# A graph attention layer: the edge loop of its second half replaced by blocks of the edge-count matrix

## Chip, cores and metric

The kernel runs on one core of one Trainium2 chip. The metric is the device time of one execution in microseconds; before the change the median of three runs was 6111.18 us (6110.32 to 6116.57).

## The reference

Four graph networks run one behind the other on 3125 nodes of 128 features and 50000 edges (sorted by target), each with a residual and a layer norm. The change lies in the last of them, two graph attention layers; the second of these has one head of 128 features:

```python
loops = jnp.arange(N)
src = concatenate([edge_index[0], loops]); dst = concatenate([edge_index[1], loops])
h1 = jax.nn.elu(gat_conv(x, src, dst, W1, att_src1, att_dst1, b1, N) + b1)     # 4 heads of 64
h2 = gat_conv(h1, src, dst, W2, att_src2, att_dst2, b2, N)                      # 1 head of 128
out = h2[:, 0, :] + b2

def gat_conv(x, src, dst, W, a_src, a_dst, b, n):
    h = (x @ W).reshape(-1, H, C)
    s_src = jnp.sum(h * a_src, -1); s_dst = jnp.sum(h * a_dst, -1)
    e = leaky_relu(s_src[src] + s_dst[dst], 0.2)
    m = segment_max(e, dst); w = exp(e - m[dst])
    alpha = w / segment_sum(w, dst)[dst]
    return segment_sum(alpha[:, :, None] * h[src], dst)
```

After it follows `x = layernorm(x + out)`. The score of an edge depends on its source and target node alone, so edges that join the same two nodes have the same weight.

## The kernel before, in words

Nodes are padded to 3200 and lie in 25 tiles of 128, a node's features along the free dimension of one partition. The kernel is a sequence of blocks; in each block every engine has its own list of instructions, and the next block begins when all have reached the end of this one. `Chain.link` makes the next VectorE instruction wait until the one given has finished.

An early stage counts the edges between all pairs of nodes into a matrix of 3200 x 3200 f32, and another writes its transpose, `adj_t` (row = source, column = target), to DRAM. The gated network ahead of the attention reads `adj_t` from there in each of its rounds.

`attention_network` (L2114) transposes X, calls `gat` (L2036) for the first layer, adds the bias and applies the ELU (L2136 to L2152: VectorE takes minimum and maximum with zero, ScalarE the exponential between), transposes the result into `h_t`, and calls `gat` again for the second layer. `gat` loads the two attention vectors (L2055), multiplies by the weights (`linear`, L722: for each node tile two products of 128 x 128 by 128 columns, four tiles in a chunk, emptied by ScalarE and VectorE in turn), forms the two node scores with VectorE operations over all 3200 columns (L2058 to L2067), and stores features and score as a table in DRAM. Then `attend_rows` (L832) loops over the edges in 416 tiles of 128, four to a group: GpSimd gathers the table rows of the sources (L1035), TensorE spreads target scores to the edges (L1088), the edges' scores run through a maximum by target (transposes, scans, L1100 to L1125), ScalarE takes the exponential (L1007), VectorE weighs the messages (L1312), TensorE sums them into target rows (L1135) and VectorE adds these to the accumulator (L1325). A last block of `gat` (L2081 to L2111) reads the features again, adds every node's edge to itself and divides. `attention_network` then loads the output bias (L2159), adds both to X (L2161 to L2164) and calls `layer_norm` (L781).

The scores' stages follow one another in order, so nothing of the second layer overlaps with the first or with the layer norm.

## Time and profile before

| | |
|---|---|
| median of the runs | 6111.18 us |
| profiled execution | 6107.36 us, of which the span from first to last instruction 6105.4 us |
| busy in the span | TensorE 4178.6 (68%), VectorE 3702.3 (61%), GpSimd 1744.8 (29%), ScalarE 1436.4 (24%) |
| mean granted TensorE clock | 0.737 of full speed |
| moved by DMA | 710.37 MB, 116 GB/s over the span |

The profile is of one execution. Times are microseconds unless marked ns. PE is TensorE's products, PEld its weight loads (beside PE), DVE is VectorE, ACT ScalarE, POOL GpSimd, SP SyncE (SPq its DMA issues). A product of f32 stands as two records, and so does its weight load. A busy time is the time in which at least one instruction of the group was recorded; the idle time behind it is put down to what ended it. A granted clock of 1.00 is 2.4 GHz and of 0.50 is 1.2 GHz; values between are means over a stretch.

### The profile page before, as it was taken

The numbers are of one execution on the slowest core, as the hardware profiler recorded it, in microseconds if no ns is written. First come the engines' busy times: TensorE is split into PE (matmuls) and PEld (weight loads), VectorE is DVE, ScalarE is ACT, GpSimd is POOL, SyncE is SP. The second block draws the span as 40 slices with busy tenths as digits, with TensorE's granted clock in tenths as the row PEclk, the third lists the DMA queues.
The fourth block names the chain that finished last, engine by engine and source line by source line (L and its number), as shares of the span: only waits on it lengthen the run. The fifth ranks groups of instructions, "written<-read, shape, count | busy, mean of one in ns | idle before, by whom it ended". The sixth has DMA issues, their size and how long they took to land. (4 is left out here: it accounts for less than half of the span.)

```text
span 6105.4 us, 93242 instructions
## 1 busy us (share of the span) xinstructions
PE 4178.6 (68%) x22251; PEld 2689.8 (44%) x22252; DVE 3702.3 (61%) x8334; ACT 1436.4 (24%) x3784; POOL 1744.8 (29%) x1773
## 2 busy tenths in 40 slices
PE   2686788876757776685666648498892777726774
PEld 1344333333335554334555424345551555525663
DVE  8988866654357776535666667502215667754555
ACT  2520000110113331012222123101101444414442
POOL 1410000000037771005666100000001766507772
PEclk7965899988966666896556669799995667765555
DMA  0002101111435551044444239464452555414443
GB/s 4 0 0 105 76 32 54 75 75 60 176 94 175 171 171 32 7 176 144 150 151 151 48 110 324 168 244 163 160 186 68 159 156 156 124 51 125 133 130 70
DMA packets 375020, 710.37 MB, mean 116 GB/s; under 512 B 57484, under 2 KB 281773, under 8 KB 352301
## 3 DMA queue, kind: packets, MB, share of 16 engines
q1 hardware_dynamic: 301613, 516.21, 24.5%
q0 software_dynamic: 73216, 192.01, 12.0%
q8 instruction: 71, 1.16, 0.1%
q14 instruction: 120, 0.98, 0.1%
HBM read 539.62 MB, written 168.40 MB: 116 GB/s over the span
## 5 line engine op out<-in xcount | busy, mean ns | idle before, releaser
L1035 POOL DMA_INDIRECT g_e_got<-relation_table,g_e_idx x832 | 804.7, 967 | 1926.1 <-ACT g_e_idx L958 1712.3
L1035 POOL DMA_INDIRECT ga_e_got<-gat_table,ga_e_idx x416 | 421.5, 1013 | 1487.9 <-ACT ga_e_idx L958 1365.8
L1661 PE MATMUL psum<-adj_hot_s,adj_hot_d 128*128 128x512 f16 (+1 forms) x2912 | 624.0, 378 | 136.7 <-issue 85.3
L1135 PE MATMUL psum<-g_e_wtd,g_e_hot 128*128 128x136 f32 x1664 | 439.7, 426 | 160.1 <-DVE g_e_wtd L1312 135.0
L1661 PEld LDWEIGHTS psum<-adj_hot_s,adj_hot_d 128*128 128x128 f16 x2912 | 277.7, 103 | 483.4 <-issue 160.1
L1035 POOL DMA_INDIRECT gb_e_got<-gat_table,gb_e_idx x416 | 398.8, 959 | 303.8 <-ACT gb_e_idx L958 192.2
L1135 PEld LDWEIGHTS psum<-g_e_wtd,g_e_hot 128*128 128x128 f32 x1664 | 355.1, 292 | 215.9 <-DVE g_acc L1325 175.4
L1644 DVE TENSOR_SCALAR adj_hot_s<-adj_wide,adj_node 128x3200 f16<-128x3200 f16 x416 | 435.6, 1047 | 0.0
L1915 PE MATMUL psum<-ggn_adj_buf,ggn_M 128*128 128x512 f32 (+1 forms) x1050 | 403.7, 547 | 2.5 <-PEq L653 2.5
L1088 PE MATMUL psum<-g_q,g_e_hot_q 128*128 x2496 | 334.4, 287 | 76.9 <-issue 44.1
L1135 PE MATMUL psum<-ga_e_wtd,ga_e_hot 128*128 128x260 f32 x832 | 329.0, 565 | 67.7 <-DVE ga_e_wtd L1312 66.3
L1088 PEld LDWEIGHTS psum<-g_q,g_e_hot_q 128*128 128x128 bf16 x2496 | 266.4, 116 | 133.9 <-issue 84.3
L1915 PEld LDWEIGHTS psum<-ggn_adj_buf,ggn_M 128*128 128x128 f32 x1050 | 188.0, 190 | 218.2 <-issue 218.2
L1325 DVE TENSOR_TENSOR g_acc<-g_acc,psum 128x136 f32 x832 | 242.7, 292 | 68.1 <-DVE g_acc L1325 35.4
L1135 PEld LDWEIGHTS psum<-ga_e_wtd,ga_e_hot 128*128 128x128 f32 x832 | 221.4, 281 | 138.3 <-issue 61.7
L1643 DVE TENSOR_SCALAR adj_hot_d<-iota,by_dst_local 128x128 f16<-128x128 f16 x416 | 105.9, 254 | 254.1 <-PE psum L1661 205.2
L1135 PE MATMUL psum<-gb_e_wtd,gb_e_hot 128*128 128x129 f32 x832 | 215.7, 440 | 59.5 <-DVE gb_e_wtd L1312 57.9
L1930 DVE COPY ggn_a_t<-psum 128x512 f32<-128x512 f32 x9 | 6.2, 692 | 400.0 <-PE psum L1915 400.0
L1676 ACT ACTIVATE adj_cum<-psum 128x2048 f32<-128x2048 f32 x25 | 46.9, 1877 | 832.2 <-PE psum L1661 832.2
L1135 PEld LDWEIGHTS psum<-gb_e_wtd,gb_e_hot 128*128 128x128 f32 x832 | 186.5, 325 | 72.7 <-DVE gb_acc L1325 48.0
L1325 DVE TENSOR_TENSOR ga_acc<-ga_acc,psum 128x260 f32 x416 | 176.2, 424 | 56.6 <-DVE ga_acc L1325 18.9
L340 PE MATMUL psum<-bd_oh_t,bd_put 125*128 125x416 f16 x800 | 159.3, 343 | 74.6 <-DVE bd_oh_t L317 57.2
(531 smaller groups left out, 7929.1 us busy)
## 6 DMA issues: line engine op xcount, KB each, us to landing
ggn_adj_buf<-adjacency_t SPq DMA_DIRECT2D x75, 1600.0 KB, 6.8
relation_table<-g_tab_out SPq DMA_DIRECT2D x50, 1024.0 KB, 3.8
adjacency<-adj_cum SPq DMA_DIRECT2D x25, 1600.0 KB, 5.2
g_e_hot_q<-by_dst_gather SPq DMA_DIRECT2D x208, 128.0 KB, 3.0
g_e_hot<-by_dst_scatter SPq DMA_DIRECT2D x52, 512.0 KB
g_e_hot_p<-by_dst_gather SPq DMA_DIRECT2D x208, 128.0 KB, 2.8
nb_cum<-adjacency SPq DMA_DIRECT2D x25, 1024.0 KB, 13.0
adjacency_t<-nb_flip SPq DMA_DIRECT2D x25, 1024.0 KB, 9.7
```

The lines of the kernel that those rows point to most:

```text
L340: last = pe.matmul(k.psum[:, v, 0:T], put[:, h, v, u, :], oh_t[:, h, u, :], start=False, stop=False)
L1035: pool.indirect_dma_start(got[:, q, u, :], None, table[:, :], bass.IndirectOffsetOnAxis(ap=idx[:, q, u:u + 1], axis=0)).then_inc(s_got[q], 16)
L1088: last = pe.matmul(k.psum[:, Q_BANK + q % 2, u * qw:(u + 1) * qw], hot_q[:, q, u * P:(u + 1) * P], queries[:, part, ds(tiles[u] * qw, qw)] ...
L1135: pe.matmul(k.psum[:, SUM_BANK + u, 0:FW], hot[:, b, q * GRP + u, :], wtd[:, q, u, :], start=True, stop=True).then_inc(s_sum[u], 1)
L1325: dve.tensor_tensor(to, to, k.psum[:, SUM_BANK + u, 0:FW], ALU.add).then_inc(s_acc[u], 1)
L1643: dve.tensor_scalar(hot_d[:, q, :], k.iota16[:, 0:P], order.local[:, t], None, ALU.is_equal)
L1644: dve.tensor_scalar(hot_s[:, q, :], wide[:, :], node[:, t], None, ALU.is_equal).then_inc(s_hot, 1)
L1661: last = pe.matmul(k.psum[:, b, 0:n], hot_d[:, q, :], hot_s[:, q, at:at + n], start=False, stop=False, skip_group_check=True)
L1676: act.activation(cum[:, j % 3, 0:half], acc[:, 0:half], ACT.Copy).then_inc(s_cum[0], 1)
L1915: pe.matmul(k.psum[:, b, 0:n], M[:, j, :], stream.buf[:, q, at:at + n], start=j == 0, stop=j == NT - 1).then_inc(stream.s_used, 1)
L1930: dve.tensor_copy(out_t[:, at:at + n], k.psum[:, b, 0:n])
```

## The change

The second layer no longer calls `gat`. The vectors of its scores are multiplied into the weight matrix (two more columns, `w2`, made on VectorE in the ELU's block), so that the weight products give features and both node scores, `h2`. A new function, `dense_attention`, goes over the matrix of edge counts in 5 blocks of 640 targets (`b`), each in 25 tiles of 128 sources (`t`), 125 steps in all. SyncE loads the 125 pieces of `adj_t` (128 x 640 f32) into a ring of 36, eight in flight. VectorE adds the identity for each node's edge to itself, and finds for every target the largest source score that has an edge (`find`): the smaller of the count and the score scaled to 0..1, kept as a running maximum, for block b+1 during the first 18 steps of block b. TensorE transposes the maxima, VectorE reduces them to the true peak of every target (`shifts`), TensorE spreads the two shifts over all partitions (`spread`) and ScalarE copies them out (`take`). In each step ScalarE forms the leaky branch (`lows`), VectorE adds the source score to the target's row and takes the larger (`powers`), ScalarE the exponential (`grow`), VectorE multiplies by the counts (`weights`), and TensorE multiplies the 128 x 640 weights, as five stationary operands, by the tile's features with a column of ones beside them (`product`), summing over the 25 source tiles in PSUM. `divide` divides by the sums and adds to X. Buffers of a step are threefold. The output bias is loaded at the start of the block and added to X there. The table in DRAM, the second edge loop and the closing block are gone; the first layer is as before.

Core of the diff (buffers, semaphores and signatures left out):

```diff
+    PER = 5
+    B, WB, C = NT // PER, PER * P, D + 1
+    N = B * NT
+    RING, LOADS, BUF = 36, 8, 3
+    FOUND, ACROSS, BEST, SPREAD, TAKE = 18, 18, 20, 21, 22
...
+                sp.dma_start(bias[:, :], row_bcast(bias_d)).then_inc(s_bias, 16)
+                for g in range(N):
+                    b, t = divmod(g, NT)
+                    if g >= LOADS:
+                        sp.wait_ge(s_in[g % LOADS], 16 * (g // LOADS))
+                    if g >= RING:
+                        sp.wait_ge(s_w, g - RING + 1)
+                    sp.dma_start(ring[:, g % RING, :], rows[t][:, b * WB:(b + 1) * WB]).then_inc(s_in[g % LOADS], 16)
...
+                def find(b, t):
...
+                    dve.wait_ge(s_in[g % LOADS], 16 * (g // LOADS + 1))
+                    if t // PER == b:
+                        own = slot[:, (t % PER) * P:(t % PER + 1) * P]
+                        c.link(dve.tensor_tensor(own, own, k.ident[:, :], ALU.add))
...
+                        c.settle()
+                        last = dve.scalar_tensor_tensor(to, slot, unit[:, t:t + 1], to, ALU.min, ALU.max)
...
+                def shifts(b):
+                    mine = dst[:, b * PER:(b + 1) * PER]
+                    dve.wait_ge(s_across, b + 2)
+                    c.link(dve.tensor_reduce(top[:, :], flat(k.psum[:, 4:6, :])[:, 0:WB].rearrange("p (u c) -> p u c", c=P),
+                                             AX.X, ALU.max))
...
+                def powers(g):
...
+                    dve.scalar_tensor_tensor(power[:, g % BUF, :], row_a[:, b % 2, :], h[:, t, 0:1], low[:, g % BUF, :],
+                                             ALU.add, ALU.max).then_inc(s_power, 1)
...
+                def weights(g):
+                    dve.wait_ge(s_grown, g + 1)
+                    if g >= BUF:
+                        dve.wait_ge(s_out, g - BUF + 1)
+                    dve.scalar_tensor_tensor(w[:, g % BUF, :], grown[:, g % BUF, :], BIG, ring[:, g % RING, :],
+                                             ALU.min, ALU.mult).then_inc(s_w, 1)
...
+                c.link(dve.tensor_tensor(X[:, :, :], X[:, :, :], over_mid(bias[:, :], NT), ALU.add))
...
+                for t in range(NT):
+                    find(0, t)
+                shifts(0)
+                for b in range(B):
+                    for t in range(NT):
+                        g = b * NT + t
+                        powers(g)
+                        if b + 1 < B:
+                            for at in range(found(t - 1), found(t)):
+                                find(b + 1, at)
+                        if g >= 1:
+                            weights(g - 1)
+                        if t == 2 and b >= 1:
+                            divide(b - 1)
+                        if t == BEST and b + 1 < B:
+                            shifts(b + 1)
...
+                def spread(b):
+                    pe.wait_ge(s_shift, 2 * b + 2)
+                    for side, bank in ((0, 6), (1, 4)):
+                        for u in range(PER):
+                            last = pe.matmul(k.psum[:, bank + u // 4, (u % 4) * P:(u % 4 + 1) * P],
+                                             shift[:, side, u:u + 1].to_broadcast([P, P]), k.ident[:, :],
+                                             start=True, stop=True)
...
+                def product(g):
+                    b, t = divmod(g, NT)
+                    pe.wait_ge(s_w, g + 1)
+                    for u in range(PER):
+                        last = pe.matmul(k.psum[:, 2 * (b % 2) + u // 3, (u % 3) * C:(u % 3 + 1) * C],
+                                         w[:, g % BUF, u * P:(u + 1) * P], h[:, t, 2:D + 3],
+                                         start=False, stop=t == NT - 1, skip_group_check=True)
...
+                def take(b):
+                    act.wait_ge(s_rows, b + 1)
...
+                    for bank, row in ((6, row_a), (4, row_b)):
+                        act.activation(row[:, b % 2, :], flat(k.psum[:, bank:bank + 2, :])[:, 0:WB], ACT.Copy)\
+                            .then_inc(s_row, 1)
...
+                    act.activation(low[:, g % BUF, :], row_b[:, b % 2, :], ACT.Identity,
+                                   bias=slow[:, t:t + 1]).then_inc(s_low, 1)
...
+                    act.activation(grown[:, g % BUF, :], power[:, g % BUF, :], ACT.Exp).then_inc(s_grown, 1)
...
+                for b in range(B):
+                    for t in range(NT):
+                        g = b * NT + t
+                        grow(g)
+                        if b + 1 < B and t == TAKE:
+                            take(b + 1)
+                        if g + 2 < N:
+                            lows(g + 2)
...
-        gat(nc, k, "gb", [h_t[:, 0, :], h_t[:, 1, :]], [wrow[:, 0, 0:D], wrow[:, 1, 0:D]], 1, D,
-            W["att_src2"].rearrange("h c -> (h c)"), W["att_dst2"].rearrange("h c -> (h c)"), order, table2, o2)
...
+                        for side in range(2):
+                            link(dve.tensor_tensor(prod[:, :, :], w2[:, :, 2:D + 2], over_mid(att[:, side, :], 2), ALU.mult))
+                            link(dve.tensor_reduce(w2[:, :, side], prod[:, :, :], AX.X, ALU.add))
...
+            linear(nc, k, "gat_h2", [h_t[:, 0, :], h_t[:, 1, :]], [w2[:, 0, :], w2[:, 1, :]], D + 2,
+                   lambda a, m: h2[:, a:a + m, 0:D + 2])
+        dense_attention(nc, k, X, h2, adj_t, W["b2"])
```

## Rows read from the trace of the kernel before

**Rows 1.** The second layer by stretches: us, busy per engine, clock, DMA share, GB/s
```profile
5430.40:5448.99 18.59, 13.71 (x100) 13.55 (x100) 2.15 (x4) 2.07 (x4) 0.00 (x0) 0.82 0.04 9
5448.99:5480.87 31.88, 0.00 (x0) 0.00 (x0) 18.27 (x14) 0.00 (x0) 0.00 (x0) 0.57 0.29 52
5480.87:6051.20 570.33, 400.52 (x2964) 344.41 (x2964) 296.10 (x1483) 246.50 (x910) 398.75 (x416) 0.54 0.45 121
6051.20:6078.16 26.96, 0.00 (x0) 0.00 (x0) 18.91 (x14) 0.34 (x2) 0.00 (x0) 0.50 0.25 64
```

**Rows 2.** Costliest instruction groups in its edge loop: busy, mean ns, idle, releaser
```profile
L1035 POOL DMA_INDIRECT gb_e_got<-gat_table,gb_e_idx x416 | 398.8, 959 | 303.8 <-ACT gb_e_idx L958 192.2 <-issue 110.9 <-ACT gb_e_msg L964 0.6
```

**Rows 3.** Longest waits in that loop: total us, times, longest
```profile
ACT gb_e_below L1004 <- DVE gb_e_diff L1304: 148.0, 57, 4.9
DVE gb_e_peak L1296 <- PE psum L1125: 81.4, 50, 2.4
```

**Rows 4.** Timeline: ELU of layer one, both transposes' end, products of layer two
```profile
5404.00 5.54 ACT L2152 ACTIVATE gat_neg<-gat_neg 128x6400 f32<-128x6400 f32 x1 [38.96 <-DVE gat_neg L2143]
5409.65 3.50 DVE L2146 TENSOR_SCALAR gat_neg<-gat_neg 128x6400 f32<-128x6400 f32 x1 [2.28 <-ACT gat_neg L2152]
...
5426.93 2.92 PE L685 MATMUL psum<-ident,gat_o 128*128 128x128 f32 x25 [0.89 <-PEq L653]
...
5434.66 13.71 PE L722 MATMUL psum<-gat_wrow,gat_h_t 128*128 128x128 f32 x100 [4.81 <-PEq L1391]
...
5440.82 0.69 DVE L671 COPY gb_h<-psum 128x512 f32<-128x512 f32 x1 [10.34 <-PE psum L722]
5447.97 0.69 DVE L671 COPY gb_h<-psum 128x512 f32<-128x512 f32 x1 [2.88 <-PE psum L722]
```

**Rows 5.** Granted clock inside those products, as in rows 1
```profile
5440.82:5447.97 7.15, 7.15 (x66) 7.15 (x65) 1.39 (x3) 1.20 (x2) 0.00 (x0) 1.00 0.01 2
```

**Rows 6.** Timeline of small chained VectorE operations
```profile
5463.09 0.20 DVE L2062 TENSOR_TENSOR gb_own<-gb_h,gb_to 128x25 f32<-128x25 f32 x1
5463.32 0.18 DVE L2064 TENSOR_SCALAR gb_peaks<-gb_own 128x25 f32<-128x25 f32 x1
```

**Rows 7.** Timeline: two-operand VectorE operations that nothing holds apart
```profile
2702.28 6.89 DVE L756 SCALAR_TENSOR_TENSOR g_q_xm<-type_row,g_x_t 128x3200 f32<-128x3200 f32 x2 [4.35 <-PEq L1461]
...
4546.45 0.56 DVE L2020 TENSOR_TENSOR ggn_gates<-psum,ggn_bias 128x384 f32<-128x384 f32 x1 [5.82 <-PE psum L2000]
4546.93 0.28 DVE L2022 TENSOR_TENSOR ggn_gates<-psum,ggn_bias 128x128 f32<-128x128 f32 x1
```

**Rows 8.** Timeline: VectorE operations with a scalar per partition
```profile
251.22 1.81 DVE L317 TENSOR_SCALAR bd_oh_t<-iota,bd_tcol 125x416 f16<-125x416 f16 x4
252.95 0.68 DVE L312 TENSOR_TENSOR bd_oh_p<-iota,bd_pcol 125x512 f16<-125x512 f16 x1
```

**Rows 9.** Timeline of ScalarE: 1024 and 512 columns, and one right behind
```profile
4549.23 1.06 ACT L2008 ACTIVATE ggn_gates<-ggn_gates 128x1024 f32<-128x1024 f32 x1 [8.79 <-DVE ggn_gates L2022]
...
5540.51 0.63 ACT L964 ACTIVATE gb_e_msg<-gb_e_got 128x512 f32<-128x512 f32 x1 [1.23 <-DVE gb_e_wtd L1312]
5541.05 0.19 ACT L958 ACTIVATE gb_e_idx<-by_dst_node 128x4 int32<-128x4 int32 x1
```

**Rows 10.** DMA at its densest, same columns as rows 1
```profile
3945.00:3950.00 5.00, 0.00 (x0) 0.00 (x0) 0.00 (x0) 0.00 (x0) 0.00 (x0) 0.50 1.03 438
```

**Rows 11.** The page's DMA queue that SyncE feeds: packets, MB, share
```profile
q1 hardware_dynamic: 301613, 516.21, 24.5%
```

**Rows 12.** Clock beside TensorE's busy time, columns as in rows 1
```profile
4546.00:4600.00 54.00, 31.18 (x172) 27.49 (x170) 40.34 (x86) 10.84 (x14) 0.00 (x0) 0.81 0.00 1
5800.00:5820.00 20.00, 15.24 (x114) 13.18 (x114) 10.82 (x57) 9.16 (x34) 15.13 (x17) 0.50 0.47 132
```

**Rows 13.** Timeline: the end of the second layer
```profile
6070.61 3.49 DVE L2162 TENSOR_TENSOR X<-X,gat_o 128x3200 f32<-128x3200 f32 x1 [4.03 <-PEq L1391]
6074.14 3.49 DVE L2163 TENSOR_TENSOR X<-X,gat_b 128x3200 f32<-128x3200 f32 x1
```

## What the change should do to the time

> **What bounds the kernel now.** The second attention layer is a stage by itself: blocks of instructions follow one another and X is needed by the layer norm behind it, so what this stage loses or gains is the kernel's. I read first the busy times by stretch: from the first weight products to the layer norm are 18.6, 31.9, 570.3 and 27.0 us [rows 1], 647.8 in all, and 570.3 of it is the edge loop. In that stretch no engine is full: TensorE is busy for 400.5 of 570.3 us, GpSimd for 398.8, VectorE for 296.1, ScalarE for 246.5, DMA 45%. Then the groups and the waits of that loop: 416 gathers of 0.96 us each keep GpSimd busy, but it stood idle for 303.8 us besides [rows 2], and ScalarE and VectorE wait for each other and for TensorE in many short pieces [rows 3]. So the loop is bound by its hand-overs, some 1.37 us for each of 416 edge tiles (570.3 / 416), and nothing of it runs beside another stage. The chain of waits at the end holds only the layer norm and tells nothing here; the stretches do.
>
> **What goes.** Everything from the old loads of the attention vectors to the layer norm's first operation at 6078.16, except the weight products. Gone are the edge loop, the score and split steps and the store of the table ahead of it (31.9), and the closing steps (27.0) [rows 1]; with them 416 GpSimd gathers and all of SyncE's one-hot loads.
>
> **Where the new stage starts.** The products start at 5434.66 after 4.81 us of waiting for the two small loads; a block turn without loads costs 0.89 [rows 4]. So 3.9 us go. The two loads move into the load ahead of the ELU: two more DMA issues, 0.8 us (0 to 1.5). The four small VectorE operations put into the ELU (256 columns, about 0.48 us each chained by the prices below, 1.9 together) lie in the 2.28 us for which VectorE waits there for ScalarE's exponential of 5.54 us [rows 4]; without that cover they would cost 1.9. The products get 130 columns for 128 and 9 chunks for 7: nothing, as evictions hide behind them. The new block starts at 5448.99 - 3.9 + 0.8 = 5445.9, and the old way from that point to the layer norm is 632.3 us.
>
> **Prices.** *VectorE.* Two scalar_tensor_tensor operations of 3200 f32 columns take 6.89 us together, one alone 3.49, so the second starts 3.40 behind the first; at 384 columns the start-to-start is 0.48 [rows 7]. Between these, 1.037 ns a column, 640 columns cost 0.745. Chained on its predecessor one costs 0.13 more (3.53 apart [rows 13] for 3.40), 0.875; a small chained one 0.23 [rows 6]. The searches and powers take their scalar from a column of SBUF: with such a scalar four operations of 416 columns start 0.433 apart (1.73 / 4) [rows 8], no dearer than a column each 1.04 ns, which would make 640 cost 0.667. I take 0.745, the nearer row in type and operands; the ends are 0.667 and 0.83 (no overlap at all). *ScalarE.* 512 and 1024 columns take 0.63 and 1.06, the next starts 0.54 after a 512 [rows 9]; 640 columns take 0.74, start-to-start about 0.65. *TensorE.* With new weights for every product, 32 f32 products of 128 columns (four chunks) take 5447.97 - 5440.82 = 7.15 us, 0.223 each [rows 4], at the full clock [rows 5]; 0.447 at the half one. Five a step: 1.12 or 2.23. *DMA.* A load of 128 x 640 is 0.328 MB. The queue moved 516.21 MB in 301613 packets in 24.5% of 16 engines' 6105.4 us [rows 11]: 79 ns for 1711 bytes, 345 GB/s over 16; at its densest 438 [rows 10]. So 0.75 to 0.95 us a load, less than a search costs.
>
> A rule speaks against the size of these loads. The Trainium skill's "DMA: Bandwidth & Descriptors", section Bandwidth, asks for 1 MiB or more in a DMA for three quarters of the peak and gives 138 GB/s at 64 KB; at that rate, an estimate by that page, the first search would wait for 59 us of loads and the stage grow by some 28. Here eight loads are in flight, and rows 10 and 11 speak for the faster price.
>
> **The new stage, in order.** (1) Up to the search: two reductions, small chained operations, two turns through TensorE, X plus bias (3.49): about 8 us, while the loads of block 0 (8.2 MB, 19 to 24 us) run. (2) The search of block 0: 25 chained operations of 0.875 and 5 diagonal additions of 128 columns at 0.32 (0.28 [rows 7] and a chain's gap): 23.5. Loads are hidden by (1) and (2) together, 31.5 us. (3) Lead-in: 5 transposes (25 took 2.92 us [rows 4]; 0.6 to 1.2), the shifts 1.8, 10 products that spread them over the partitions (2.2 to 4.5), two ScalarE copies 1.3, one low, one power: 10. (4) Blocks 0 to 3: per block 25 powers, 25 weights and 25 searches of the next block, 75 x 0.745 = 55.9; diagonals 1.6; seven searches directly behind another, 0.9; shifts 1.8; and a stall at the block's turn. ScalarE takes the new rows after step 22, and its wait for the spreading holds up the lows and exponentials queued behind it, and so VectorE's powers of step 24. From the end of the shifts: weights of step 20 after 1.5, its products after 2.7, the spreading after 5.0, copies 6.3, low 6.95; VectorE gets there at 4.4. Stall 2.6 at the full clock, 5.8 at the half. Block: 62.8, four 251.2. (5) The divisions of four blocks within later ones, 2 small and 5 of 128 columns each (0.2 apart by the slope above), 1.4: 5.6. (6) Block 4, without searches: 50 x 0.745 = 37.3 (ScalarE needs 25 x 1.3 beside it). (7) Last products and division: 3. Sum 8 + 23.5 + 10 + 251.2 + 5.6 + 37.3 + 3 = 338.6.
>
> The waits that the change adds. A search waits for its load, with powers and weights queued behind it: the ring of 36 holds the next load at least three steps (7 us) before it is used. SyncE waits for freed slots with only later loads behind it. Weights wait for products three steps back: at 1.12 or 2.23 us a step against 2.5 that is met. TensorE's clock: beside VectorE-bound work of the same kind of products TensorE was busy for 31.2 of 54 us and granted 0.81, in the present loop for 15.2 of 20 and granted 0.50 [rows 12]. Of the new stage's half-clock surcharge (below) I put in a tenth, 4 us: 343.
>
> The layer norm starts at 5445.9 + 343 + 0.5 (block turn) = 5789.4, not 6078.16: 288.8 less. The profiled execution took 6107.36 us (span 6105.4 and 2.0 around it), so 5818.6 by its own; the median of the runs is 3.8 above it, and the forecast for the median is 6111.18 - 288.8 = 5822.
>
> **Rivals.** *TensorE at half clock.* A block then needs 25 x 2.23 + 1.2 + 4.5 = 61.6 us of TensorE beside 62.8 of VectorE: still no bound, but turns stall some 4 us longer, the lead-in 3, and block 4 becomes TensorE's, 55.9 for 37.3: 38 in all, 34 beyond what I put in: 5856. For it: the present loop's clock; against: a TensorE that is nearly always busy, as in rows 5, was granted 1.00. 12%.
>
> *Two f32 operands from SBUF halve VectorE's rate.* All 375 large operations would cost 0.667 more, 250 us, and the turn stalls vanish: 6063. Against it: just such an operation takes 1.04 ns a column [rows 7], but with an immediate scalar, not one from a column. 4%. The Trainium skill says this for scalar_tensor_tensor with two non-bf16 SBUF sources ("Vector Engine (DVE) Microarchitecture Reference", section Points that are easy to get wrong). By that rule the forecast would be this rival's; rows 7 do not bear it out.
>
> *The steps run in series (slower).* If powers, exponential, weights and products of a step follow one another and the next step starts behind them, a step costs 0.83 + 0.74 + 0.83 + 1.3 to 2.4 + four hand-overs of 0.1 to 0.2, and a search of 0.75: about 5.2. Then 125 x 5.2 - 25 x 0.75 + 41.5 + 20 = 693 for 632: 6172. It decides from 4.7 us a step on. For it: the present loop is bound in just this way [rows 3]. Against it: three buffers of each kind, weights put one step behind powers, lows two steps ahead. 4%.
>
> **How the numbers follow.** Forecast 80%, half clock 12, halved rate 4, series 4. The forecast's bounds: 0.667 an operation and no stalls, 375 x 0.078 + 10 = 39 less, 5783; 0.83 an operation, 32 more, half of the half-clock surcharge, 17, and slower first loads, 10: 5881. Range 5785 to 5880, which takes in the half clock and leaves out 8% and a little of the forecast's own ends. About 0.2% (12 us) is what a measurement here tells from no change. Faster by more: 0.95; within it 0.01 (between the cases of 6063 and 6172); slower 0.04.
>
> **What would show it.** In the profile of after: VectorE some 90% busy in the new stage and its large operations 0.83 long, 0.745 apart; about 63 us between the divisions of blocks; a wait of VectorE for ScalarE's lows once a block; hardly any wait for loads after the first ones; five products in 1.1 to 1.3 us where the clock is granted; GpSimd idle. Steps of 5 us, operations of 1.5 us, or VectorE waiting for TensorE in most steps would prove me wrong.

## The result and the profile after

The changed kernel took 5832.6 us (median of four runs, 5829.71 to 5839.03) beside 6113.88 us for the kernel before: a ratio of 0.954 (95% interval 0.9523 to 0.9556). The forecast was 5822 with a range of 5785 to 5880. The profiled execution took 5830.59 us, of which the span is 5828.5.

The layer norm's first operation starts at 5801.14 where the forecast had 5789.4; before it was 6078.16. The stretches of the new layer, from the end of the weight products to the layer norm, answer to [rows 1]; the columns are the same (duration, busy time and instructions of PE, PEld, DVE, ACT and POOL, granted clock, DMA share, GB/s).

```profile
5429.37:5441.39 12.02, 11.45 (x100) 11.25 (x100) 2.26 (x4) 2.27 (x5) 0.00 (x0) 1.00 0.01 3
...
5441.39:5451.01 9.62, 0.65 (x3) 0.37 (x3) 5.58 (x14) 0.00 (x0) 0.00 (x0) 0.64 0.73 266
5451.01:5476.50 25.49, 0.00 (x1) 0.01 (x1) 22.87 (x30) 0.00 (x0) 0.00 (x0) 0.50 0.96 366
5476.50:5486.68 10.18, 6.61 (x27) 5.45 (x27) 1.69 (x6) 2.16 (x4) 0.00 (x0) 0.58 0.00 0
5486.68:5554.50 67.82, 45.02 (x265) 41.40 (x265) 63.57 (x89) 39.51 (x55) 0.00 (x0) 0.77 0.42 117
...
5755.00:5801.14 46.14, 38.51 (x272) 33.68 (x272) 43.91 (x68) 37.32 (x52) 0.00 (x0) 0.96 0.00 1
```

First the weight products, then prelude (the steps up to the search), search of block 0, lead-in (from the search to the first power), a stretch that begins with the first block and ends 2.8 us behind it, and the last block with the closing steps. In [rows 1] no engine was full in the edge loop; here VectorE is busy for 63.57 of 67.82 us in the stretch of the first block, and GpSimd not at all. Over the 359.7 us it is 322.9, 90%. Who waits for whom in the new stage, where [rows 3] had engines waiting for each other (total, times, longest; the longest of each kind):

```profile
ACT gd_grown L2344 <- DVE gd_power L2213: 110.4, 79, 3.6
PE psum L2300 <- DVE gd_w L2220: 86.0, 64, 6.4
DVE gd_power L2213 <- ACT gd_low L2337: 21.0, 5, 7.0
DVE X L2242 <- DMA gd_bias<-in_L_gnn_b: 3.5, 1, 3.5
DVE gd_part L2227 <- PE psum L2300: 1.7, 1, 1.7
```

ScalarE and TensorE wait for VectorE; VectorE waits five times for ScalarE's lows (the lead-in and the four turns from one block to the next), once for the bias and once for the last products. There is no wait for a count tile. The costliest groups of VectorE in the stage (count, busy time, mean ns, idle time before; powers, searches, weights):

```profile
L2213 DVE SCALAR_TENSOR_TENSOR gd_power<-gd_row_a,gat_h,gd_low 128x640 f32<-128x640 f32 x125 | 109.6, 877 | 21.0 <-ACT gd_low L2337 21.0
L2189 DVE SCALAR_TENSOR_TENSOR gd_most<-gd_ring,gd_unit,gd_most 128x640 f32<-128x640 f32 x120 | 105.7, 881 | 7.1
L2220 DVE SCALAR_TENSOR_TENSOR gd_w<-gd_grown,gd_ring 128x640 f32<-128x640 f32 x125 | 102.0, 816 | 0.1
```

And its timeline (start, duration, what it is, in brackets a wait ahead of it): the bias and the chained searches of block 0, a turn, some steps, and the end.

```profile
5446.15 3.49 DVE L2242 TENSOR_TENSOR X<-X,gd_bias 128x3200 f32<-128x3200 f32 x1 [3.46 <-DMA gd_bias<-in_L_gnn_b]
5455.78 20.66 DVE L2189 SCALAR_TENSOR_TENSOR gd_most<-gd_ring,gd_unit,gd_most 128x640 f32<-128x640 f32 x21
...
5545.66 2.40 PE L2284 MATMUL psum<-ident,gd_shift 128*128 128x128 f32 x20
5550.14 0.88 DVE L2213 SCALAR_TENSOR_TENSOR gd_power<-gd_row_a,gat_h,gd_low 128x640 f32<-128x640 f32 x1 [2.69 <-ACT gd_low L2337]
...
5565.14 0.88 DVE L2189 SCALAR_TENSOR_TENSOR gd_most<-gd_ring,gd_unit,gd_most 128x640 f32<-128x640 f32 x1
5565.94 0.82 DVE L2220 SCALAR_TENSOR_TENSOR gd_w<-gd_grown,gd_ring 128x640 f32<-128x640 f32 x1
5566.67 0.88 DVE L2213 SCALAR_TENSOR_TENSOR gd_power<-gd_row_a,gat_h,gd_low 128x640 f32<-128x640 f32 x1
5567.47 1.86 DVE L2189 SCALAR_TENSOR_TENSOR gd_most<-gd_ring,gd_unit,gd_most 128x640 f32<-128x640 f32 x2
5569.25 0.82 DVE L2220 SCALAR_TENSOR_TENSOR gd_w<-gd_grown,gd_ring 128x640 f32<-128x640 f32 x1
...
5680.09 3.81 PE L2284 MATMUL psum<-ident,gd_shift 128*128 128x128 f32 x20
5685.99 0.89 DVE L2213 SCALAR_TENSOR_TENSOR gd_power<-gd_row_a,gat_h,gd_low 128x640 f32<-128x640 f32 x1 [4.32 <-ACT gd_low L2337]
...
5749.42 3.31 PE L2284 MATMUL psum<-ident,gd_shift 128*128 128x128 f32 x20
5754.81 0.89 DVE L2213 SCALAR_TENSOR_TENSOR gd_power<-gd_row_a,gat_h,gd_low 128x640 f32<-128x640 f32 x1 [4.33 <-ACT gd_low L2337]
...
5756.35 0.88 DVE L2213 SCALAR_TENSOR_TENSOR gd_power<-gd_row_a,gat_h,gd_low 128x640 f32<-128x640 f32 x1
5756.49 1.38 PE L2300 MATMUL psum<-gat_h,gd_w 128*128 128x129 f32 x10 [1.52 <-DVE gd_w L2220]
...
5799.01 0.18 DVE L2227 RECIPROCAL gd_part<-psum 128x3 f32<-128x3 f32 x1 [1.70 <-PE psum L2300]
5801.14 3.49 DVE L797 TENSOR_REDUCE gat_ln_m<-X 128x25 f32<-128x3200 f32 x1 [0.32 <-PEq L2162]
```

A search starts 0.80 before the weights behind it (5565.14 to 5565.94), the weights 0.73 before the next power, a power 0.80 before its search; two searches in a row take 1.78 (5567.47 to 5569.25), so the second starts 0.98 behind the first. In block 0 all are chained, 20.66 / 21 = 0.98 each. A step with one search is thus 2.33, without one 1.53. The turn costs 2.69 where TensorE spreads in 2.40 us, and 4.32 and 4.33 where it takes 3.81 and 3.31; there the products ahead of it were slow too, and the spreading ended 6.83 us behind the shifts and not 5.20.

### The profile page after: what moved, and what is told of

It is laid out like the page before. It is cut to its first block and busy times, and to the rows that moved or that the text cites. A ratio compares the mean times of both kernels' runs of the same rounds, so it can differ in the third digit from the quotient of the medians.

```text
span 5828.5 us, 82178 instructions
## 1 busy us (share of the span) xinstructions
PE 3999.6 (69%) x20675; PEld 2550.7 (44%) x20676; DVE 3694.1 (63%) x7307; ACT 1376.7 (24%) x3133; POOL 1350.2 (23%) x1357
## 5 line engine op out<-in xcount | busy, mean ns | idle before, releaser
L1088 PE MATMUL psum<-g_q,g_e_hot_q 128*128 x2496 | 333.5, 288 | 74.9 <-issue 44.5
L1325 DVE TENSOR_TENSOR g_acc<-g_acc,psum 128x136 f32 x832 | 242.1, 291 | 68.8 <-DVE g_acc L1325 34.6
L2300 PE MATMUL psum<-gat_h,gd_w 128*128 128x129 f32 x1250 | 210.8, 331 | 89.4 <-DVE gd_w L2220 86.0
L2300 PEld LDWEIGHTS psum<-gat_h,gd_w 128*128 128x128 f32 x1250 | 189.6, 236 | 111.1 <-DVE gd_w L2220 109.2
L1325 DVE TENSOR_TENSOR ga_acc<-ga_acc,psum 128x260 f32 x416 | 176.1, 423 | 57.8 <-DVE ga_acc L1325 18.9
L1004 ACT ACTIVATE g_e_below<-g_e_diff 128x32 f32<-128x32 f32 x208 | 47.7, 229 | 692.5 <-DVE g_e_diff L1304 690.0
```

The costliest lines, as they stand in the source:

```text
L1004: act.activation(below[:, q, :], diff[:, q, :], ACT.Relu, scale=-1.0).then_inc(s_below, 1)
L1088: last = pe.matmul(k.psum[:, Q_BANK + q % 2, u * qw:(u + 1) * qw], hot_q[:, q, u * P:(u + 1) * P], queries[:, part, ds(tiles[u] * qw, qw)] ...
L1325: dve.tensor_tensor(to, to, k.psum[:, SUM_BANK + u, 0:FW], ALU.add).then_inc(s_acc[u], 1)
L2300: last = pe.matmul(k.psum[:, 2 * (b % 2) + u // 3, (u % 3) * C:(u % 3 + 1) * C], w[:, g % BUF, u * P:(u + 1) * P], h[:, t, 2:D + 3], start ...
```

## The experiments

The measure of all of them is the new stage in the profile: from the first VectorE operation of `dense_attention` to the first of the layer norm, 359.7 us in the changed kernel. Two profiles of the changed kernel give 359.7 and 360.0 us for it, while the medians of its runs lay 6 us apart (5832.6 and 5838.9), so this measure is the finer one. It has a scatter of its own: a turn costs about 1.6 us more where TensorE is slow in it. Both profiles had two such turns, other kernels have none to four, and differences of a few us have to be read with that.

| kernel | stage, us | ratio to the kernel before (95% interval) | granted clock in the stage |
|---|---|---|---|
| changed | 359.7 | 0.954 (0.9523 to 0.9556) | 0.78 |
| e1_few_searches | 279.6 | 0.941 (0.9395 to 0.9426) | 0.88 |
| e2_immediate | 342.9 | 0.9527 (0.9511 to 0.9543) | 0.80 |
| e3_products_twice | 385.0 | 0.9595 (0.9579 to 0.9611) | 0.94 |
| e4_take_later | 352.4 | 0.9543 (0.9528 to 0.9559) | 0.77 |
| e5_one_buffer | 514.1 | 0.9801 (0.9781 to 0.9821) | 0.57 |
| e6_bias_later | 357.5 | 0.9552 (0.9536 to 0.9568) | 0.77 |
| e7_two_loads | 372.0 | 0.9571 (0.9555 to 0.9587) | 0.76 |
| e8_bias_take | 344.3 | 0.9538 (0.9522 to 0.9554) | 0.76 |
| e9_changed_again | 360.0 | 0.9557 (0.9544 to 0.957) | 0.75 |
| e10_bias_last | 344.1 | 0.9526 (0.9513 to 0.9539) | 0.78 |
| e11_gpsimd_weights | 381.6 | 0.9592 (0.9579 to 0.9605) | 0.72 |
| e12_unchained | 336.8 | 0.9519 (0.9506 to 0.9532) | 0.78 |

The theory: VectorE sets the pace of the new stage, and the 17 us that the stage is longer than forecast are mostly a dearer price of operations that take their scalar from a column. The rivals: hand-overs between engines or TensorE set it. Each row of the table is one profile.

**Leave out VectorE's work.**

```diff
+                    if b >= 1 and 0 < t < NT - 1:
+                        return
                     if t == 0:
                         last = dve.tensor_scalar(to, slot, unit[:, t:t + 1], None, ALU.min)
```

> Left out: of the searches for the maximum of blocks 1 to 4 all but the first and the last tile (23 of 25 in each block, 92 operations of VectorE of 128x640); the loads, the waits for them and the diagonal additions stay, so the shift is taken from two tiles only. Theory (VectorE sets the pace of the new stage): in the changed kernel such an operation starts 0.80 us behind its predecessor, so 92 x 0.80 = 74 us go from the 359.4 us of the stage, less what TensorE then holds back, because a step without a search is 1.53 us of VectorE beside 1.38 us of products at the full clock: 60 to 74 us less, a stage of 285 to 300 us, all blocks as long as the last one (some 40 us). Rival (the hand-overs between the engines, or TensorE, set the pace, and the searches lie in VectorE's gaps): less than 20 us go, and VectorE's idle time grows by what it no longer does.

The stage fell by 80.1 us to 279.6, more than the 60 to 74 of the theory and far from the rival's 20. For 92 operations that is 0.87 each: in a block 18 searches cost 0.80 and the seven that stand directly behind another 0.98, 0.85 in the mean; I had counted all of them at 0.80, and TensorE held back little, since its clock rose to 0.88.

**Double TensorE's work.**

```diff
+                    for twice in range(2):
                         for u in range(PER):
                             last = pe.matmul(...,
-                                             start=False, stop=t == NT - 1, skip_group_check=True)
+                                             start=False, stop=t == NT - 1 and twice == 1, skip_group_check=True)
```

> Every one of the 625 products of the new stage is issued twice, so sums and denominators are both doubled and their ratio is the same. Theory (VectorE sets the pace, TensorE has room): five more products are 1.1 to 1.4 us at the full clock in a step of 2.5 us of VectorE, so blocks 0 to 3 hardly grow (0 to 5 us each at the turn, where the products of the steps before the spreading lie in the way); the last block, with 1.53 us of VectorE a step, becomes TensorE's: 25 x (2.5 - 1.6) = 23 us more. In all 20 to 40 us more, a stage of 380 to 400 us. Rival (TensorE sets the pace or is level with it): 125 x 1.1 to 1.4 = 138 to 175 us more.

25.3 us more, for 625 further products. The four blocks with searches are 67.5 to 70.0 us long for 65.0 to 68.8, 7.5 more in all, of which 4.2 are their turns (4.55 each). The last block is 18.9 longer and TensorE's, and 1.1 less went ahead of the first. The clock was 0.94 for 0.78, so a product cost less than in the changed kernel. The stretches below are not the blocks: the first two lie mostly in blocks 0 and 1, the last holds the end of block 3 and block 4.

```profile
5500.00:5569.00 69.00, 58.17 (x474) 56.49 (x473) 59.35 (x83) 37.66 (x53) 0.00 (x0) 0.93 0.39 110
5569.00:5634.00 65.00, 57.30 (x485) 55.17 (x484) 62.82 (x93) 35.39 (x50) 0.00 (x0) 1.00 0.41 117
...
5770.00:5843.90 73.90, 71.74 (x642) 71.47 (x640) 49.99 (x74) 41.75 (x58) 0.00 (x0) 1.00 0.00 1
```

Both runs together say that VectorE is the bound of blocks 0 to 3, and that TensorE had room there for the same products once more.

**The price of a scalar from a column.**

```diff
-                        last = dve.scalar_tensor_tensor(to, slot, unit[:, t:t + 1], to, ALU.min, ALU.max)
+                        last = dve.scalar_tensor_tensor(to, slot, 0.5, to, ALU.min, ALU.max)
...
-                                             row_a[:, b % 2, :], h[:, t, 0:1], low[:, g % BUF, :],
+                                             row_a[:, b % 2, :], 0.5, low[:, g % BUF, :],
```

> Changed in the computation: the scalar of the chained searches and of the powers is the constant 0.5 where it was a column of SBUF (the source's score), so scores and maxima are others; every instruction, its size, its wait and its order stay. Theory (the surplus of 16 us over the forecast is a dearer price of operations whose scalar is a column: 0.88 us long and some 0.80 apart, where the weights with an immediate scalar are 0.82 long): searches and powers come down to 0.82 us, 0.73 to 0.75 apart, and the stage of 359.4 us shrinks by 245 x 0.06 = 15 us, to about 345. Rival (the length is due to the operands' place, to the operations minimum and maximum, or to the transfers that write SBUF beside them, and not to the scalar): the operations stay at 0.88 us and the stage at 357 to 361 us.

16.8 us less, 342.9 (the theory had 345). Powers and searches became as short as the weights, and the same count of instructions stood in the same order:

```profile
L2220 DVE SCALAR_TENSOR_TENSOR gd_w<-gd_grown,gd_ring 128x640 f32<-128x640 f32 x125 | 102.4, 819 | 0.1
L2213 DVE SCALAR_TENSOR_TENSOR gd_power<-gd_row_a,gd_low 128x640 f32<-128x640 f32 x125 | 102.4, 819 | 19.5 <-ACT gd_low L2337 19.5
L2189 DVE SCALAR_TENSOR_TENSOR gd_most<-gd_ring,gd_most 128x640 f32<-128x640 f32 x120 | 98.7, 822 | 7.0
```

So it is the column, not the operation (minimum and maximum stayed) nor where its operands lie: 877 and 881 ns against 819 and 822, 0.80 start-to-start against 0.73. At the price of an immediate scalar, near the 0.745 that I had taken for all, the stage is 342.9 for the forecast 343; that it comes so close is luck in part, since the smaller misses below and the 4 us put in for the clock cancel.

**The stall at the turn.**

```diff
-    FOUND, ACROSS, BEST, SPREAD, TAKE = 18, 18, 20, 21, 22
+    FOUND, ACROSS, BEST, SPREAD, TAKE = 18, 18, 20, 21, 23
```

> ScalarE takes the spread rows of the next block behind step 23 instead of 22, so the lows and exponentials of one more step stand ahead of its wait for the spreading. Theory (the stall at the block's turn, 2.7 us in the changed kernel, comes from this wait in ScalarE's queue): VectorE's wait falls by 1 to 2 us a turn, four turns, 4 to 8 us less in the stage of 359.4 us. Rival (the turn is set by TensorE's spreading itself, and the rows come late wherever ScalarE waits for them): the wait only moves to the next power, and the stage stays at 358 to 361 us, or grows by 1 us a turn.

7.3 us less. VectorE's four waits at the turns were 2.69, 2.69, 4.32 and 4.33 in the changed kernel, 14.0 in all, and here 1.31, 2.94, 1.31 and 1.31, 6.9. The place where ScalarE waits is what sets them, as the prediction had it: 1.4 us less at each turn. The other 1.6 us are that one turn was slow here and two were in the changed kernel.

**One buffer of each kind: towards the rival of the series.**

```diff
-    RING, LOADS, BUF = 36, 8, 3
+    RING, LOADS, BUF = 36, 8, 1
```

> Lows, powers, exponentials and weights have one buffer each where the changed kernel has three; nothing else differs. This makes the rival of the prediction true: a power waits for the exponential of the step before it to have read its buffer, the next low for that power, the exponential for the weights, the weights for the products, so a step is no longer shorter than the sum of its parts that hang together. Worked out from the changed kernel's durations: low 0.82, power 0.88, exponential 0.74, weights 0.82 and products 1.4 to 2.5 with hand-overs of about 0.1 to 0.2 each. If only neighbours wait for each other, a step is about 3.4 us with a search (2.53 before) and 2.6 us without (1.53 before), so 100 x 0.9 + 25 x 1.1 = 117 us more, a stage of about 475 us. If the whole chain goes round with the products in it (the rival's 5.2 us a step), 125 x 5.2 - 25 x 0.75 + 42 = 673 us. If three buffers never mattered: 360 us.

154 us more, between the two reckonings, and the step shows why (a power, its wait for the exponential, two searches, weights, products). The order of the instructions is that of the changed kernel, with the weights one step behind the power, so this is not yet the rival's full series:

```profile
5700.78 0.89 DVE L2213 SCALAR_TENSOR_TENSOR gd_power<-gd_row_a,gat_h,gd_low 128x640 f32<-128x640 f32 x1 [0.96 <-ACT gd_grown L2344]
5701.58 1.87 DVE L2189 SCALAR_TENSOR_TENSOR gd_most<-gd_ring,gd_unit,gd_most 128x640 f32<-128x640 f32 x2
5703.36 0.82 DVE L2220 SCALAR_TENSOR_TENSOR gd_w<-gd_grown,gd_ring 128x640 f32<-128x640 f32 x1
5704.24 2.52 PE L2300 MATMUL psum<-gat_h,gd_w 128*128 128x129 f32 x10 [1.85 <-DVE gd_w L2220]
5705.15 0.89 DVE L2213 SCALAR_TENSOR_TENSOR gd_power<-gd_row_a,gat_h,gd_low 128x640 f32<-128x640 f32 x1 [0.96 <-ACT gd_grown L2344]
```

4.37 us here and 3.51 in a step with one search, so the pairs of neighbours bind, not the whole round. In the last block I had 2.6; it was 3.51 too (powers at 5935.33 and 5938.84), because weights then wait for products, and these take 2.52 at the clock of 0.50 that TensorE has in that stretch (5900 to 5960). Even so the kernel took 2.0% less than the one before (interval 1.8 to 2.2).

**The bias off the path.**

```diff
-                dve.wait_ge(s_bias, 16)
-                c.link(dve.tensor_tensor(X[:, :, :], X[:, :, :], over_mid(bias[:, :], NT), ALU.add))
...
                 shifts(0)
+                dve.wait_ge(s_bias, 16)
+                c.link(dve.tensor_tensor(X[:, :, :], X[:, :, :], over_mid(bias[:, :], NT), ALU.add))
```

> The addition of the bias to X, with its wait for the bias's transfer, is moved from ahead of the search of block 0 to behind the shifts of block 0, where VectorE waits some 7 us for the first low; nothing else is changed. Theory (in the changed kernel this wait of 3.5 us and the 3.5 us of the addition stand on the path, because the search behind them has its loads already): the search starts some 6 to 7 us earlier, the wait ahead of the first power falls from 7.0 to 3.5, and the stage of 359.7 us becomes 353 to 354. Rival (the loads of block 0 are what the search waits for, as the step of the prediction had it that hides them under prelude and search): the search starts earlier but then waits for its loads, and the stage stays within 2 us of 359.7.

2.2 us less where 6 to 7 were expected. The search could have started 6.6 us earlier but waited 2.9 for its first tile, so the first power came 4.1 earlier, and 1.6 of it went at the turns, whose waits were 4.32, 4.33, 4.25 and 2.69, 15.6 where they had been 14.0: three slow turns for two, which the move of the bias does not explain. My theory held for the prelude only; the rival, that the search waits for its loads, was half right.

**Loads in flight.**

```diff
-    RING, LOADS, BUF = 36, 8, 3
+    RING, LOADS, BUF = 36, 2, 3
```

> Two loads of count tiles are in flight at most, where the changed kernel has eight. Theory (the loads are hidden because many run at once; with two a load of 320 KB lands about 2.8 us behind its issue, so one comes each 1.4 to 1.5 us): the search of block 0 goes by the loads, 25 x 1.45 = 36 us less what ran ahead of it in the prelude (8 us), 28 us for 25.5, 3 to 14 us more in all; the later blocks take a load each 2.5 us and stay as they are: a stage of 363 to 374 us. Rival (by the rule on DMA sizes the loads are bound by their size, however many there are): the search is as long as it is with eight, and the stage stays within 2 us of 359.7.

12.3 us more. VectorE waits 11.9 us for tiles in the search of block 0 (15 waits), but the bias came 1.1 earlier and searches behind a wait save the gap of a chain, so the first power came 9.2 later. The other 3.0 us are the turns: all four were slow (17.2 us for 14.0), which is in the 24.1 below for the 21.0 of the changed kernel. The load rate in that search, beside the 366 GB/s of the changed kernel above, and these waits:

```profile
5455.00:5490.00 35.00, 0.00 (x0) 0.00 (x0) 22.04 (x31) 0.00 (x0) 0.00 (x0) 0.50 0.71 201
...
DVE gd_power L2213 <- ACT gd_low L2337: 24.1, 5, 6.9
DVE gd_most L2189 <- DMA gd_ring<-adjacency_t: 11.9, 15, 1.0
```

**Versions that join the parts.** e8_bias_take joins the bias moved back with longer turns; e10_bias_last also issues the bias's load behind the tiles of block 0; e9_changed_again is the changed kernel beside it.

```diff
-    FOUND, ACROSS, BEST, SPREAD, TAKE = 18, 18, 20, 21, 22
+    FOUND, ACROSS, BEST, SPREAD, TAKE = 17, 17, 19, 20, 23
```

> A version that joins two of the parts: the bias added behind the shifts of block 0, and the block's turn stretched: the search of the next block is spread over 17 steps instead of 18, its transposes stand at step 17, its shifts behind step 19, the spreading at step 20, and ScalarE takes the rows behind step 23. Nothing of the computation is changed. Theory (wait for the bias and stall at the turn are separate losses on VectorE's path): 6 to 7 us from the first, 2.7 us at each of four turns from the second, so 16 to 18 us less, a stage of 342 to 344 us. Rival (one loss hides the other, or the shorter search makes a new wait for TensorE's transposes): less than 10 us.

> The changed kernel as it is, beside the two versions that follow, on one chip, as their measure: 359.7 us from the new block's first operation to the layer norm, and a ratio of 0.954 to the kernel before, whatever theory holds.

> The version of before with the bias added behind the shifts of block 0 and the stretched turns, and now also the bias's load issued behind the 26th count tile, not ahead of the first. Theory (in e8_bias_take the first operation of the search waited 2.6 us for the first count tile, which has 64 KB of bias ahead of it on the queue): 0.2 to 0.5 us less than the 344.3 us of that version, 343.8 to 344.1; beside the changed kernel 15 to 16 us less, 0.26%. Rival (the first tile lands when it lands, 5.3 us behind the block's start, whatever stands before it): 344.3.

e8_bias_take: 15.4 us less than the changed kernel, a little under the theory; its four turns cost 0.58 each. e10_bias_last: 344.1, another 0.2 less as expected, but that is no more than the 0.3 between two profiles of one kernel, and it came about in another way: the search started 2.55 us earlier and ended 1.5 earlier, and most of that was lost again behind it. Beside e9_changed_again (360.0) it gains 15.9 us, and the intervals of the two ratios do not meet.

**Weights on GpSimd.**

```diff
+            @block.gpsimd
+            def _(pool):
...
+                    c.link(pool.tensor_scalar(cut[:, :], grown[:, g % BUF, :], BIG, None, ALU.min))
+                    pool.tensor_tensor(w[:, g % BUF, :], cut[:, :], ring[:, g % RING, :], ALU.mult).then_inc(s_wp, 1)
```

> The same version with the weights of every third step made on GpSimd (minimum and product as two chained operations of 128x640), 42 of VectorE's 375 large operations, and four buffers for three; the computation is the same. Theory (VectorE is the bound, GpSimd and SBUF are free beside it): 42 x 0.73 = 31 us go, a stage of 312 to 318 us. GpSimd needs some 3 us for the two, by the 1.16 us of its product of 512 columns of 16 bits elsewhere in the same profile, in three steps of 7 us; so it is no bound. Rival (VectorE and GpSimd hold each other up at SBUF, or the weights come so late that TensorE and ScalarE make VectorE wait): VectorE's operations get longer than 0.88 and 0.82 us, or it waits for exponentials, and the stage stays at 340 us or more.

37.5 us more than e10_bias_last instead of 31 less. VectorE did 42 operations less and was busy for 354 us, not 323. The timeline tells what happened:

```profile
5507.27 1.81 POOL L2299 TENSOR_SCALAR gd_cut<-gd_grown 128x640 f32<-128x640 f32 x1 [4.67 <-ACT gd_grown L2377]
5507.31 1.35 DVE L2203 SCALAR_TENSOR_TENSOR gd_most<-gd_ring,gd_unit,gd_most 128x640 f32<-128x640 f32 x1
5508.59 0.81 DVE L2236 SCALAR_TENSOR_TENSOR gd_w<-gd_grown,gd_ring 128x640 f32<-128x640 f32 x1
5509.15 1.63 POOL L2300 TENSOR_TENSOR gd_w<-gd_cut,gd_ring 128x640 f32<-128x640 f32 x1
5509.32 2.15 DVE L2227 SCALAR_TENSOR_TENSOR gd_power<-gd_row_a,gat_h,gd_low 128x640 f32<-128x640 f32 x1
5511.39 0.87 DVE L2203 SCALAR_TENSOR_TENSOR gd_most<-gd_ring,gd_unit,gd_most 128x640 f32<-128x640 f32 x1
...
L2227 DVE SCALAR_TENSOR_TENSOR gd_power<-gd_row_a,gat_h,gd_low 128x640 f32<-128x640 f32 x125 | 143.7, 1153 | 7.3 <-ACT gd_low L2370 7.3
```

The power that starts just behind GpSimd's product ends 0.69 behind its end (5511.47 and 5510.78): it ran as if it had waited for GpSimd to be done. The next operation starts 2.07 behind it, where 0.80 is usual; beside GpSimd's minimum it is 1.28. Some 1.27 + 0.48 = 1.75 us of VectorE for this pair of GpSimd, where a pair took 3.8 us itself in the mean, to save 0.73. Not every pair met VectorE at work: by the means (powers 1153 ns for 877, searches 994 for 881, weights 861 for 816) the 42 pairs cost it 52 us, 1.2 each. That is the rival, with a price on it. The Trainium skill, page "SBUF — State Buffer", section Who interferes with whom, says that a VectorE instruction with two inputs in SBUF contends with a GpSimd instruction that reads SBUF, and that the shared ports are locked exclusively, so that the order of issue decides who is held up. The trace agrees that they contend (2.15 us for 0.88 beside the product). Beside the minimum, which reads SBUF too and ran 1.81 us, the search lost only 0.48, so that row does not show a lock for a whole instruction.

**Searches that do not follow on each other.**

```diff
-                    slot, to = ring[:, g % RING, :], most[:, b % 2, :]
+                    slot, to = ring[:, g % RING, :], most[:, b % 2 if b else t % 2, :]
...
                         if b + 1 < B:
-                            for at in range(found(t - 1), found(t)):
+                            for at in range(found(t - 1), found(t))[:1]:
                                 find(b + 1, at)
                         if g >= 1:
                             weights(g - 1)
+                        if b + 1 < B:
+                            for at in range(found(t - 1), found(t))[1:]:
+                                find(b + 1, at)
```

> The version e10_bias_last with searches that no longer follow directly on the one whose result they need: in block 0 even and odd tiles have a maximum each, joined by one more operation at the end, and in later blocks the second search of a step stands behind the weights. The computation is the same. Theory (a search directly behind another starts 0.98 us after it, one behind another operation 0.80, and these 0.18 are on VectorE's path): 8 second searches in each of four blocks, 32 x 0.18 = 5.8 us; in block 0 20 x 0.18 = 3.7 less the joining, 0.9: 8.6 us less than the 344.1 us of that version, 335.5. Rival for block 0 (its loads, 0.328 MB at some 380 to 410 GB/s, are 0.80 to 0.86 us each, and hold the faster search up): 0 to 2 us there, and waits for count tiles appear: 337 to 338.5. Rival for the whole (the 0.18 lie under waits that come back elsewhere): 344.

7.3 us less than e10_bias_last, a stage of 336.8 for the theory's 335.5, but the miss is not where the rival of the loads has it. The first power came 3.4 us earlier (theory 2.8), and the waits for tiles are 1.0 us in both versions, so the loads did not hold up the faster search. Blocks 0 to 3 became only 3.9 shorter (theory 5.8): in each of them not eight but five or six searches had stood directly behind one another 0.98 apart (22 in all; the others follow the short first one or begin with a diagonal addition), and some 0.75 us came back as waits near the turns. In block 0 the searches now start 0.80 apart:

```profile
5453.96 0.29 DVE L2185 TENSOR_TENSOR gd_ring<-gd_ring,ident 128x128 f32<-128x128 f32 x1 [0.84 <-DMA gd_ring<-adjacency_t]
...
5456.53 12.82 DVE L2190 SCALAR_TENSOR_TENSOR gd_most<-gd_ring,gd_unit,gd_most 128x640 f32<-128x640 f32 x16
5469.53 4.20 DVE L2190 SCALAR_TENSOR_TENSOR gd_most<-gd_ring,gd_unit,gd_most 128x640 f32<-128x640 f32 x5 [0.18 <-DMA gd_ring<-adjacency_t]
```

By the stage this is the shortest version that computes the same, 23 us below the changed kernel. Its ratio of 0.9519 is not told apart from the 0.9526 of e10_bias_last, whose interval overlaps with its own.

## Why the prediction was right, and where it was off

Term by term, in us:

| term of the sum | forecast | measured | by which rows |
|---|---|---|---|
| start of the new block | 5445.9 | 5441.4 | products end at 5441.39 |
| (1) up to the search | 8 | 9.6 | 5441.44 to 5451.01 |
| (2) search of block 0 | 23.5 | 25.5 | to 5476.5 |
| (3) lead-in | 10 | 10.2 | to 5486.68 |
| (4) and three of (5): blocks 0 to 3 | 255.4 | 269.7 | to 5756.35 |
| one of (5), (6) and (7): block 4, closing | 41.7 | 44.5 | to 5801.14, less 0.32 |
| clock | 4 | within the rows above | |

**The mechanism was right.** VectorE is the bound (e1, e3), at 90% of the stage. Steps overlap by their three buffers (e5), the turn waits once a block for lows held up by ScalarE's wait (e4), loads hide when they are eight deep (e7) and the prelude gives them a start (e6), GpSimd is idle, the four small operations in the ELU lie in its wait, which fell from 2.28 [rows 4] to 0.45 us. The divisions of blocks lie 67.2, 68.7 and 64.8 apart for the forecast 63.

**The term that was mis-sized is the large operation of VectorE.** I took 0.745 for all and kept 0.667 and 0.83 as ends. It holds for an immediate scalar, 0.73; with a column it is 0.80, and for powers and searches that makes 50 x 0.055 = 2.8 us a block. The step that failed is the reading of [rows 8], from which I concluded that a scalar from a column makes an operation no dearer. Those operations have one tensor of 16 bits and are of another kind; [rows 7], which I trusted for the price, had immediate or no scalars, and the shorter of its operations took one tensor from PSUM, so nothing in the trace of before had both a column and two tensors in SBUF, and the surcharge of a column had to stand in the sum as an unknown. e2 shows it alone: 16.8 us, of which 14.3 to 15 are the price itself (245 x 0.058 by the mean durations above, 245 x 0.061 by the starts), 1.2 are at the turns, where one came slow and not two, and the rest lies ahead of the first power.

**Smaller ones.** A chained search costs 0.18 more than an unchained one, not 0.13: with the column's price 0.98 for 0.875, which is the 2.0 us of (2). The turns cost 14.0 for the 10.4 that I put in, since two of the four came when TensorE was not at its full clock (spreading in 3.81 and 3.31 us, not 2.40); these 3.6 us are what the 4 us of clock stood for, as the lead-in's 10 us had room for its spreading of 4.64. In (1) I listed no wait for the bias, though X plus bias stood in the list and its load is issued with the tiles: 3.46 us. The start came 4.5 earlier: 1.8 because the first layer ended earlier in this execution, 0.7 because the first transposes behind the ELU took 4.81 us for 5.51, 2.3 because the products took 11.45 us where [rows 4] has 13.71, less 0.2 because the two loads moved ahead of the ELU cost 1.04 (a wait of 5.39 for 4.35) where the sum had 0.8, for which it gave no row. The products ran at a clock of 1.00 for the 0.82 of [rows 1], and TensorE came to them 0.94 us behind its transposes, not 4.81; that the one made the other was not tested. I had kept their time as it was.

**The old loop.** The prediction called it bound by hand-overs and read 303.8 us of idle time of GpSimd in [rows 2]. Of these, 177.3 stand ahead of the loop's first gather. Inside the loop the gathers start 1.26 us apart from first to last (524.3 us for 415), 0.96 of work and 0.30 behind it, and no idle time between them is longer than 0.3 us (waits from 5530 to 6040, as total, times, longest):

```profile
POOL gb_e_got L1035 <- issue: 100.9, 331, 0.3
POOL gb_e_got L1035 <- ACT gb_e_idx L958: 14.0, 46, 0.3
```

So, as far as the trace shows, GpSimd's gathers set the old loop's pace, and the others' waits in [rows 3] lay beside them; only the last 44 us of the loop lie behind the last gather. No term of the sum hangs on it, since the whole loop went; but the rival of the series loses what spoke for it.

**The rivals.** *Half clock*: the mean grant was 0.78, so its price came in part, at the lead-in and at two turns. *Halved rate*: an operation would last 1.4 us; the large ones last 0.82 to 0.89. The rule of the Trainium skill ("Vector Engine (DVE) Microarchitecture Reference", section Points that are easy to get wrong) that two such sources halve the rate of scalar_tensor_tensor is not borne out by these rows. *Steps in series*: e5 takes the overlap by buffers away and gives 514 us for the 693 that I reckoned, 3.51 to 4.37 us a step, since with the instructions in this order only neighbouring operations exclude each other; so with one buffer the change is still faster than the old loop. A full series of 5.2 us a step was not run, and what it would cost stays as reckoned. On loads, the Trainium skill's rule of 1 MiB or more ("DMA: Bandwidth & Descriptors", section Bandwidth) had led to an estimate of 28 us more; eight loads of 320 KB in flight move 366 GB/s in the search, and no such time is lost. With two in flight it is 201 GB/s, and the first power comes 9.2 us later (e7): how many are in flight decided here.

**The sum.** 359.7 for 343, 4.5 earlier at the start, 0.5 of block turn within: the layer norm started 11.7 us later than forecast, and the profiled execution took 5830.6 for 5818.6. The early start hides 4.5 us of the stage's miss, and no term foresaw it: that much of the closeness is luck.

**What stays open.** Why TensorE is granted the full clock at some turns and not at others with the same work ahead of them was not settled.

## What to carry to other kernels

When a change moves work to one engine, its time is a count of operations times a price, so the price must come from rows that agree in every operand: type, number of tensors, where the scalar comes from, and whether the operation follows on the one whose result it needs; where no row does, keep the surcharge as an unknown in the sum. A group's idle time may lie ahead of the loop that it is read for: look at the longest gap inside. In a stage bound by VectorE, order its instructions so that no operation stands directly behind the one it reads (7.3 us here for a mere change of order and a second accumulator), and put work that waits for a transfer where VectorE waits anyway (4.1 us up to the first power in e6). Do not hand its work to GpSimd before a run has shown what each operation there costs VectorE.

## What the runs showed of the hardware

- A VectorE operation of 128 x 640 f32 with two tensors in SBUF lasts 0.82 us with an immediate scalar and 0.88 with one from a column of SBUF; the next starts 0.73 and 0.80 behind it, and 0.98 if it needs the result of one with a column.
- Beside a busy VectorE, GpSimd's product of the same size takes 1.66 us and its minimum 2.14 us in the mean; in the pair shown VectorE loses 1.27 and 0.48 us beside them, over all 42 pairs 1.2 a pair.
- TensorE's granted clock in the stage was 0.78 as changed, 0.94 with each product twice (1.00 from the second block on), 0.57 where every step waits for its neighbours. A product of 129 columns with new weights is 1.38 / 5 = 0.28 us at the full clock and 2.52 / 5 = 0.50 at the half.
- In the search of block 0, loads of 320 KB move 366 GB/s with eight in flight and 201 with two.
